# A state space block and an expert FFN on one core: sequences written out, and the FFN's steps in another order

**Profiler page.** One profiled execution on the slowest core, in us unless ns is written; L12 is line 12 of the kernel. 1 busy time (PEld: TensorE's weight loads), 2 busy tenths in 40 slices (PEclk: granted clock), 3 DMA queues, 4 the chain that ended last, 5 costly groups with the idle time before them and its releaser, 6 DMA issues.

```text
span 664.6 us, 12174 instructions
## 1 busy us (share of the span) xinstructions
PE 532.6 (80%) x3390; PEld 362.9 (55%) x3390; DVE 445.0 (67%) x1295; ACT 392.6 (59%) x627; POOL 350.5 (53%) x811
## 2 busy tenths in 40 slices
PE   0887379888988888889888988668579899889991
PEld 0566135555555555556555655546437666666671
DVE  5762437797797697788679779546646656666551
ACT  0865547767776866876676787431255465454551
POOL 5850015647566566575566567556452544354334
PEclk9996679999999999999999999787669999899997
DMA  9300000000000000000000000000055545566421
GB/s 250 89 1 6 16 1 2 10 11 17 18 3 17 20 2 16 18 1 16 18 2 16 18 1 16 16 1 16 23 139 132 143 109 124 130 147 158 130 66 36
DMA packets 35949, 32.57 MB, mean 49 GB/s; under 512 B 7115, under 2 KB 25340, under 8 KB 35899
## 3 DMA queue, kind: packets, MB, share of 16 engines
q1 hardware_dynamic: 34651, 31.53, 18.5%
q10 hardware_dynamic: 1248, 0.48, 0.3%
HBM read 23.05 MB, written 4.65 MB: 42 GB/s over the span
## 4 chain that ended last, share of the span: by engine, by line
PE 36%; DVE 25%; issue 13%; POOL 10%; DMA 9%; ACT 5%; SPq 2%; DVEq 1%; POOLq 1%; ACTq 0%
DVE xbc L976 9%; PE proj L1240 7%; DMA hs<-gates 5%; PE proj L1292 5%; PE ys_bank L1222 4%; PE ys_bank L1313 4%; DVE st L875 4%; DVE LE L964 3%; PE tail_bank L1251 2%; PE ys_bank L1213 2%; DVE mv L879 2%; DMA gates<-LE 2%; POOL xn_tile L780 2%; PE tail_bank L1178 1%; SPq L462 1%
## 5 line engine op out<-in xcount | busy, mean ns | idle before, releaser
L976 DVE SCALAR_TENSOR_TENSOR xbc<-proj,cw,xbc 128x1021 f32<-128x1021 f32 (+2 forms) x90 | 115.1, 1279 | 14.3 <-ACT xbc L564 12.2
L760 POOL TENSOR_TENSOR Xw<-Xdt,dec_all 128x256 f32<-128x256 f32 x56 | 34.5, 616 | 136.1 <-DVE Xdt L957 136.1
L1240 PE MATMUL proj<-xT_all,w_in 128*128 (+1 forms) x180 | 91.4, 632 | 9.8 <-DVE xbc L976 9.1
L553 ACT ACTIVATE LE<-exp_bank 128x1024 f32<-128x1024 f32 x64 | 65.5, 1024 | 29.6 <-PE exp_bank L1193 29.3
L1097 DVE TENSOR_TENSOR xbc<-exp_bank,LE 128x512 f32<-128x512 f32 x64 | 42.7, 687 | 48.5 <-ACT exp_bank L637 47.7
L752 POOL TENSOR_TENSOR LE<-LE,xbc 128x512 f32<-128x512 f32 x56 | 71.4, 1276 | 0.0
L637 ACT ACTIVATE exp_bank<-proj,b 128x512 f32<-128x512 f32 x64 | 42.2, 663 | 41.7 <-PE proj L1292 36.1
L1292 PE MATMUL proj<-xT_all,w 128*128 128x512 f32 x128 | 65.4, 625 | 0.4
L564 ACT ACTIVATE xbc<-proj,cb,cw 128x1024 f32<-128x1024 f32 x30 | 36.1, 1204 | 42.8 <-PE proj L1240 42.8
L1222 PE MATMUL ys_bank<-LE,Xdt 128*64 128x128 f32 x512 | 53.1, 292 | 1.6 <-POOL LE L752 1.3
L1240 PEld LDWEIGHTS proj<-xT_all,w_in 128*128 128x128 f32 x180 | 32.2, 199 | 37.1 <-issue 23.5
(11 more groups left out here) (170 smaller groups left out, 1330.3 us busy)
## 6 DMA issues: line engine op xcount, KB each, us to landing
LE<-gates SPq DMA_DIRECT2D x32, 512.0 KB, 6.3
x_all<-in_u SPq DMA_DIRECT2D x16, 256.0 KB, 5.5
x_all<-on SPq DMA_DIRECT2D x16, 256.0 KB, 2.3
out_dram<-LE SPq DMA_DIRECT2D x16, 256.0 KB, 2.3
csl<-cs_rows SPq DMA_DIRECT2D x48, 4.0 KB
w<-in_W SPq DMA_DIRECT2D x2, 256.0 KB
w_in<-in_in_proj_w ACTq DMA_DIRECT2D x1, 386.0 KB, 5.1
csr<-cs_rows SPq DMA_DIRECT2D x16, 12.0 KB
```

What stands on the lines that cost most here:

```text
L553: nc.scalar.activation(LE[:, k % TPS, :, :], exp_bank[:, :, :], ACT.Exp).then_inc(S["exp_done"], 1)
L976: nc.vector.scalar_tensor_tensor(y, seq_cols[pair_of(s, JOBS.index(c))][:, 0:SEQ - late], cw[:, c, i:i + 1], y, ALU.mult, ALU.add).then_in ...
L1240: last = mm(seq_pair[pair_of(s, k)][:, m, :], w_in[:, col:col + P], xT_all[:, ds(at, MW)] if not isinstance(at, int) else xT_all[:, at:at ...
```

**Timings so far.**

| | before |
|---|---|
| median of 3 runs | 664.58 us (662.02 to 667.81) |
| the profiled execution's own time | 666.69 us |
| its span | 664.6 us |
| granted clock of TensorE, mean over the span | 0.926 |
| busy: TensorE matmul / weight load | 532.6 us (80%) / 362.9 us (55%) |
| busy: VectorE / ScalarE / GpSimd | 445.0 (67%) / 392.6 (59%) / 350.5 us (53%) |
| instructions | 12174 |
| TensorE busy in the 50 us from 240 us (scan, loop) | 44.03 us, clock 1.00 |
| TensorE busy in the 40 us from 600 us (FFN) | 36.75 us, clock 1.00 |
| the chain that ended last, whole span | PE 36%, DVE 25%, issue 13%, POOL 10%, DMA 9%, ACT 5% |

**Reference program.**

```python
x = u
x = x + layernorm(ssd(layernorm(x)))
x = x + layernorm(ffn(layernorm(x)))

def ssd(u):                                   # INTER 256, 4 heads of 64, state 128
    z, xBC, dt = split(u @ in_proj_w)
    xBC = silu(causal_conv1d(xBC, conv_w, conv_b))          # 4 taps, 512 channels
    x, B, C = split(xBC)
    dt = softplus(dt + dt_bias); A = -exp(A_log)
    y = scan_over_tokens(x, dt, A, B, C) + D_param * x      # runs along each sequence
    g = y * silu(z)
    g = g * rsqrt(mean(g * g) + EPS) * norm_w
    return g @ out_proj_w

def ffn(x):                                   # 8 experts of 64, best 2 for each token
    scores = sigmoid(x @ gate_W) * route_scale
    gate = best two scores, divided by their sum, 0 for the other experts
    h = gelu(x @ W1[e] + b1[e]); y = h @ W2[e] + b2[e]
    return sum over e of gate[e] * y + gelu(x @ Ws1 + bs1) @ Ws2 + bs2
```

**Modification.** All eight sequences are written out, so every address and every value that is waited for is a constant, and the calls of settle are gone. The stage tile and its copy are gone: the logits read the turned rows from xT_all, and the semaphore xft_done counts one step a group instead of two. In PAIR the transfer of the rows (shares) stands ahead of the broadcast (gates) of the next group, the second products are put between other first products, and the statistics of a group's result come at the start of the next pair. In FIRST, the list ahead of sequence 0, a few norm, dt and silu steps change places.

```diff
-        stage = sb("stage", [P, MW])
...
         PAIR = [
-            ('reduce', 1), ('tail', 0, 2), ('weigh', 1), ('gates', 0, 1), ('tail', 0, 3), ('newton', -1, 0),
-            ('first', 0, 0, 0), ('second', -1, 1, 0), ('second', -1, 1, 1),
-            ('first', 0, 0, 1),
-            ('first', 0, 0, 2), ('second', -1, 1, 2), ('apply', -1, 0), ('gated', 0, 0, 0),
-            ('first', 0, 0, 3), ('output', -1, 0), ('store', -1, 0), ('gated', 0, 0, 1), ('gated', 0, 0, 2),
-            ('first', 0, 0, 4), ('second', -1, 1, 3), ('stats', -1, 1), ('newton', -1, 1),
-            ('first', 0, 1, 0), ('turn', 1), ('gates_out', 1), ('gated', 0, 0, 3), ('gates', 1, 0), ('shares', 0, 1),
-            ('first', 0, 1, 1),
-            ('first', 0, 1, 2),
-            ('first', 0, 1, 3), ('gated', 0, 1, 0), ('compare', 2), ('apply', -1, 1), ('second', 0, 0, 0),
-            ('gated', 0, 1, 1), ('output', -1, 1), ('tail', 0, 4), ('store', -1, 1),
-            ('first', 0, 1, 4), ('gated', 0, 1, 2), ('second', 0, 0, 1), ('shares', 1, 0), ('keep', 2),
-            ('gated', 0, 1, 3), ('second', 0, 0, 2), ('scores', 0), ('second', 0, 0, 3), ('stats', 0, 0),
+            ('stats', -1, 0), ('gates', 0, 1), ('tail', 0, 2),
+            ('first', 0, 0, 0), ('reduce', 1), ('weigh', 1), ('tail', 0, 3), ('newton', -1, 0),
+            ('first', 0, 0, 1), ('second', -1, 1, 0),
+            ('first', 0, 0, 2), ('second', -1, 1, 1),
+            ('first', 0, 0, 3), ('second', -1, 1, 2), ('gated', 0, 0, 0), ('gated', 0, 0, 1), ('apply', -1, 0),
+            ('output', -1, 0), ('store', -1, 0),
+            ('first', 0, 0, 4), ('turn', 1), ('second', -1, 1, 3), ('gates_out', 1),
+            ('first', 0, 1, 0), ('shares', 0, 1),
+            ('first', 0, 1, 1), ('gated', 0, 0, 2), ('stats', -1, 1), ('newton', -1, 1),
+            ('first', 0, 1, 2), ('gates', 1, 0), ('gated', 0, 0, 3),
+            ('first', 0, 1, 3), ('compare', 2), ('apply', -1, 1), ('gated', 0, 1, 0), ('output', -1, 1),
+            ('gated', 0, 1, 1), ('gated', 0, 1, 2), ('second', 0, 0, 0), ('tail', 0, 4), ('keep', 2),
+            ('store', -1, 1), ('shares', 1, 0), ('scores', 0),
+            ('first', 0, 1, 4), ('gated', 0, 1, 3), ('second', 0, 0, 1), ('second', 0, 0, 2), ('second', 0, 0, 3),
         ]
...
-        def settle(eng):
-
-            eng.sem_inc(S["settled"], 1)
...
             emit(-1, 1, False, True, False)
-            emit(0, 0, True, True, False)
-            with eng.Fori(0, (NSEQ - 2) // 2) as i:
-                emit(i * 2 + 1, 1, True, True, True)
-                emit(i * 2 + 2, 0, True, True, True)
-            if before_scan:
-                before_scan()
-            emit(NSEQ - 1, 1, True, False, True)
+            for n in range(NSEQ):
+                if before_scan and n == NSEQ - 1:
+                    before_scan()
+                emit(n, n % 2, True, n < NSEQ - 1, n > 0)
...
                     if what == "x1":
                         g = (s - k) * 2 + k
                         sp.wait_ge(S["x1_done"], g + 1)
-                        settle(sp)
-                        sp.dma_start(x_all[:, ds(g * MT, MT), :] if not isinstance(g, int)
-                                     else x_all[:, g * MT:(g + 1) * MT, :], on[:, k, :, :]).then_inc(x1_saved[k], 16)
+                        sp.dma_start(x_all[:, g * MT:(g + 1) * MT, :], on[:, k, :, :]).then_inc(x1_saved[k], 16)
...
                         act.wait_ge(S["tr_done"], g + 1)
-                        wait(act, "lg_done", g)
-                        nc.scalar.activation(stage[:, :], tail_bank[:, :], ACT.Copy).then_inc(S["xft_done"], 1)
-                        nc.scalar.activation(xT_all[:, ds(g * MW, MW)] if not isinstance(g, int)
-                                             else xT_all[:, g * MW:(g + 1) * MW], tail_bank[:, :], ACT.Copy
+                        nc.scalar.activation(xT_all[:, g * MW:(g + 1) * MW], tail_bank[:, :], ACT.Copy
                                              ).then_inc(S["xft_done"], 1)
...
-                            dec = dec_all[:, T, :] if isinstance(T, int) else dec_all[:, ds(T, 1), :].rearrange(
-                                "p t h -> p (t h)")
+                            dec = dec_all[:, T, :]
...
-                        wait(pe, "xft_done", 2 * g - 2)
+                        wait(pe, "xft_done", g - 1)
...
-                            pe.wait_ge(S["xft_done"], 2 * g)
+                            pe.wait_ge(S["xft_done"], g)
...
-                        pe.wait_ge(S["xft_done"], 2 * g + 1)
+                        pe.wait_ge(S["xft_done"], g + 1)
                         turned_free(("lg_read", g + 1))
                         for t in range(MT):
                             last = mm(bt_bank[:, 2 * P + t * NE:2 * P + (t + 1) * NE],
-                                      stage[:, tile_of(t)], w_gate[:, :], start=True, stop=True)
+                                      xT_all[:, (g * MT + t) * P:(g * MT + t + 1) * P], w_gate[:, :], start=True, stop=True)
...
                 wait(pe, "gelu_done", g * NF + n - 1)
-                settle(pe)
                 bank = proj_bank[(q * NF + n) % 2]
                 if j < NPAIR:
                     at = g * MW
-                    src = xT_all[:, ds(at, MW)] if not isinstance(at, int) else xT_all[:, at:at + MW]
+                    src = xT_all[:, at:at + MW]
```

More of the change, by code:

```diff
@@ L13, in ssd_moe_block @@
     ALU, ACT = mybir.AluOpType, mybir.ActivationFunctionType
-    ds = bass.ds
     P = 128
@@ L175, in ssd_moe_block @@
         gd = nc.dram_tensor("gates", (NP, PT * NE, P), f32, kind="Internal").ap()
-        names = """settled started first_consts consts consts_cast zeroed fixed_in rows_out
+        names = """started first_consts consts consts_cast zeroed fixed_in rows_out
             p0_chain p0_newton p0_tr p0_evac p0_dt pre_exp pre_dve pre_pe
@@ L194, in wait @@
         def wait(eng, name, value):
-            if isinstance(value, int) and value <= 0:
+            if value <= 0:
                 return
@@ L224, in ssd_moe_block @@
             ('coefs', 0), ('norm', 0), ('norm', 1), ('stats', 0), ('norm', 2), ('turn', 0), ('turn', 1), ('stats', 1),
-            ('coefs', 1), ('norm', 3), ('norm', 4), ('job', 0), ('turn', 2), ('stats', 2), ('turn', 3), ('norm', 5),
-            ('conv', 0), ('norm', 6), ('conv', 1), ('coefs', 2), ('dt', 0), ('turn', 4), ('norm', 7), ('dt', 1),
-            ('job', 1), ('conv', 2), ('dt', 2), ('turn', 5), ('norm', 8), ('turn', 6), ('norm', 9), ('turn', 7),
+            ('coefs', 1), ('norm', 3), ('job', 0), ('turn', 2), ('norm', 4), ('stats', 2), ('turn', 3), ('norm', 5),
+            ('conv', 0), ('norm', 6), ('conv', 1), ('coefs', 2), ('norm', 7), ('dt', 0), ('turn', 4), ('job', 1),
+            ('dt', 1), ('conv', 2), ('dt', 2), ('turn', 5), ('norm', 8), ('turn', 6), ('norm', 9), ('turn', 7),
             ('dt', 3), ('turn', 8), ('job', 4), ('dt', 4), ('conv', 3), ('turn', 9), ('norm', 10), ('dt', 5),
-            ('dt', 6), ('norm', 11), ('coefs', 3), ('job', 2), ('dt', 7), ('turn', 10), ('norm', 12), ('norm', 13),
-            ('conv', 4), ('dt', 8), ('conv', 5), ('turn', 11), ('turn', 12), ('job', 3), ('turn', 13), ('dt', 9),
-            ('stats', 3), ('dt', 10), ('turn', 14), ('conv', 6), ('conv', 7), ('silu', 1), ('dt', 11), ('norm', 14),
+            ('dt', 6), ('norm', 11), ('coefs', 3), ('job', 2), ('dt', 7), ('turn', 10), ('norm', 12), ('conv', 4),
+            ('norm', 13), ('dt', 8), ('conv', 5), ('turn', 11), ('turn', 12), ('job', 3), ('turn', 13), ('dt', 9),
+            ('stats', 3), ('dt', 10), ('turn', 14), ('conv', 6), ('conv', 7), ('dt', 11), ('silu', 1), ('norm', 14),
             ('dt', 12), ('conv', 8), ('norm', 15), ('dt', 13), ('conv', 9), ('conv', 10), ('turn', 15), ('dt', 14),
@@ L318, in pair_of @@
         def pair_of(s, k):
-            return k % 2 if isinstance(s, int) and s < 0 else 0
+            return k % 2 if s < 0 else 0
         def held_by(s, k):
-            if isinstance(s, int) and s < 0:
+            if s < 0:
                 return (s, k - 2)
@@ L327, in held_by @@
                 return (s, k - 1)
-            return (s - 1, NJOB - 2 if isinstance(s, int) and s == 0 else NJOB - 1)
+            return (s - 1, NJOB - 2 if s == 0 else NJOB - 1)
         READY = {"compare": 2, "keep": 2, "reduce": 1, "weigh": 1, "turn": 1, "gates_out": 1}
@@ L418, in load_rows @@
                 to = slice(half * HT, (half + 1) * HT)
-                sp.dma_start(csr[0:3, to, :], cs_rows[:, ds(at, HT * H * P)].rearrange("k (t n) -> k t n", t=HT)
+                sp.dma_start(csr[0:3, to, :], cs_rows[:, at:at + HT * H * P].rearrange("k (t n) -> k t n", t=HT)
                              ).then_inc(cs_in[half], 16)
                 for k in range(3):
-                    src = cs_rows[k, ds(at, HT * H * P)].rearrange("(t h l) -> h t l", t=HT, h=H)
+                    src = cs_rows[k, at:at + HT * H * P].rearrange("(t h l) -> h t l", t=HT, h=H)
```

(41 more changed lines are left out.)

4 lines of the change are left out of this document (removed).

**After the run.**

| | before | changed |
|---|---|---|
| median | 664.57 us (662.02 to 667.81) | 645.1 us (642.77 to 645.86) |
| the profiled execution's own time | 666.69 us | 642.77 us |
| its span | 664.6 us | 640.9 us |
| TensorE matmul / VectorE / ScalarE busy | 532.6 / 445.0 / 392.6 us | 527.3 / 444.0 / 383.7 us |
| instructions | 12174 | 10785 |

A forecast was written before the change was run, and what follows sets the result against it. In the scan loop no engine was full and a chain of waits passed between VectorE, TensorE and ScalarE; in the FFN TensorE was nearly full. 664.6 - 8 (scan) - 8 (FFN) - 1 (copy) = about 648 us, range 635 to 659 us.

The forecast's parts named there:

- The sign: Whole kernel: faster by over 1% at chance 0.88, within 1% at 0.08, slower by over 1% at 0.04.
- the two places: The loop over sequences 1 to 6, about 285 us, and the expert FFN from about 520 us on.
- the main mechanism: Expert FFN: gate rows issued ahead of two broadcasts on their queue should arrive before TensorE asks; most of 10.6 us goes.
- the FFN's term: Expert FFN: most of TensorE's 10.6 us wait for the gate rows goes, some stays; 8 us saved.
- scan term: Loop over sequences 1 to 6: writing it out gives back about 8 us, with 4 and 16 us as ends.
- the handovers between TensorE, ScalarE and VectorE over two banks: Expert FFN: turns between these engines keep some of the 10.6 us wait, leaving 8 us of gain.
- The spreading of the second products among the first ones: Expert FFN: second products of a pair placed among first ones, within the 8 us; no size of its own.
- the loop's seams: Scan loop: a seam costs about 0.9 us, three or four seams about 3 us.
- registers and increments: Scan loop bodies: register arithmetic, address registers and extra semaphore increments cost about 1 us for each of six sequences.
- these 11 points: Scan: "issue" share 19.0% in the loop against 7.9% in sequence 0; body costs taken as a small part of the gap.
- The dropped copy: Copy through the stage tile: ScalarE work, off the chain nearly everywhere; below 1 us.
- The way to a slower kernel: Six written-out bodies each stall 3 us on instruction fetch, FFN order gives nothing: about 675 us; slower by over 1%: 0.04.

**Why the prediction came out right, and where its terms were off.**

The forecast was 648 us with a range of 635 to 659 us, and the changed kernel took 645.1 us: 3.0% faster where 2.5% was forecast. Timed once more, beside the kernel before, it gained 22.0 us (643.4 against 665.3 us). The sign, the two places and the main mechanism held; the size of the FFN's term was too small. The closeness of the total owes something to chance: a scan term a little too large stood beside an FFN term that was too small.

**The main cause is the place of one small transfer in the queue.** Before, the 16 KB of gate rows were issued behind two broadcasts of 512 KB, and TensorE waited for them once in each of six pairs of groups, 10.6 us in all. With that single entry of the list moved and the rest of the kernel as before, the waits for the rows went away and the kernel took 652.0 us beside 665.3 us. In a kernel with the written-out sequences the same move took the time from 654.2 to 643.6 us. The Trainium skill says, in DMA: Bandwidth & Descriptors, Queues, rings and completion order, that each DMA engine consumes the descriptors of one ring in ring order. The trace is in line with that: the rows issued at 584.28 us were there at 590.4 us, and the broadcasts ahead of them, issued from 582.93 us on, land 6.3 us after their issue (median).

**The FFN term, forecast at 8 us, was mis-sized.** Issuing the rows earlier was expected to give back most of the wait, with the handovers between TensorE, ScalarE and VectorE over two banks keeping part of the 10.6 us. They kept nothing: in the six pairs of groups between the first and the 13th output of the FFN, TensorE was idle for 0.25 of 105.54 us, after 11.2 of 120.24 us. The stretch shrank by 14.7 us. Of this 10.9 us is idle time and 3.8 us is busy time. Nearly all of the busy time goes with the clock: in the profile of the kernel before, two of the six pairs had a granted clock of 0.92 and took 18.45 and 19.41 us of TensorE, where the same pairs took 16.61 and 17.80 us at 1.00 in the kernel with only the loop written out. Moved alone among written-out sequences, where both kernels ran at a clock of 1.00, the one entry gave 10.1 us in these pairs and 10.6 us on the medians. That is the size of the term: the whole wait, and not three quarters of it.

**Whether the slower clock is part of the effect stays open.** Two kernels with the same waits (the old FFN list with the sequences written out, with and without the increments and the copy) had a clock of 1.00 in all six pairs, so the waits do not always bring it. But the 18 executions of the kernel before that were timed beside the experiments spread from 662.4 to 670.3 us. The two at a mean granted clock of 0.933 took 662.4 and 663.5 us, and the four at 0.921 or 0.922 took 669.0 to 670.3 us. The four executions of it with the one entry moved took 651.3 to 652.4 us, at 0.927 to 0.930. Their gain of 13.3 us on the medians is more than the 10.6 us of waits, and the difference may be stretches at a slower clock that came less often. Four executions, and one profile of each kernel, do not show it.

**The spreading of the second products among the first ones** was expected to help the same term. It is a second remedy for the same wait: with the rows issued late it saved 7.1 us of the pairs by itself, and with the rows issued early 0.3 us.

**The scan term, forecast at 8 us, held.** In the profiles the six sequences of the loop lost 6.7 us, and the scan as a whole 6.9 us. Written out alone, with all else as before, they lost 5.2 us, and the kernel took 662.4 us beside 667.1 us. The forecast of 3 us for the loop's seams was above what was found: the two inner seams cost 0.7 to 1.0 us each, and the entry and the exit cannot be told from the body. The 1 us a sequence forecast for registers and increments was near: the bodies cost 0.5 to 0.7 us each, and the copy and the increments 0.25 us more. The chain of waits had 19.0% of time in which an engine waited for nothing visible in the loop, and 7.9% in sequence 0. Taking only a small part of these 11 points as the gain was right, since 11 points of 285 us would have been 32 us. The Trainium skill says, in Runtime: NRT & Kernel Launch, Instruction fetch mechanics, that a taken branch out of the fetched window forces a fetch before execution can go on. The trace is in line with that at the seam, where VectorE started 0.62 us after what it waited for and 0.03 us with the loop written out, but no run here separates the fetch from the branch itself or from the registers that are set there.

**The dropped copy, forecast at below 1 us,** took 8.9 us of ScalarE's busy time away. Together with the increments it is worth 1.6 us in the scan; which of the two it is was not tried, and so it stays open whether the term held.

**The way to a slower kernel,** a stall of 3 us for instructions in each written-out sequence, did not happen. Five of the six sequences took 46.67 us each to within 0.01 us, while the instruction queues moved 0.70 MB in place of 0.55 MB.

**What the dropped increments, the dropped copy and the new list ahead of sequence 0 are worth together stays open.** Between the kernel with only the loop written out and the one that has all of the change but the FFN list, the medians went from 662.4 to 654.2 us, by 8.2 us, more than the loop's own 4.7 us. The two profiles account for 5.9 us of it: 1.6 us in the six sequences, 2.4 us in the six FFN pairs (118.4 against 115.9 us, both at a clock of 1.00), 1.5 us ahead of sequence 0, where single profiles differ by as much, and 0.4 us elsewhere. The FFN has no such copy, so its part would be the increments, but with the rows issued first the like two kernels took 106.8 and 105.9 us, only 0.9 us apart. The forecast priced these parts at 1 us for the copy and at a share of the 1 us a sequence, and nothing for the FFN; none of the three was tried alone. Why the clock of two pairs fell in one execution of the kernel before is open as well.

**What to carry to other kernels.**

Where a nearly full engine waits for a small transfer, look first at what stands ahead of it in its queue: issuing the urgent 16 KB ahead of two broadcasts that nobody needs yet brought no new wait on TensorE and was worth 2% of this kernel (652.0 us against 665.3 us). When such a wait is all that keeps the engine from being full, count the whole of it as the gain, and do not add the gain of a second remedy for the same wait. Writing out a hardware loop whose bodies are 95 us long gave 0.7% (0.4 to 1.1%); marks that both kernels have (one instruction in each sequence or pair) price such a change better than shares of a chain.

**What the runs showed of the hardware.**

- The 16 KB transfer took about 6 us behind two broadcasts of 512 KB on the same queue; the broadcasts themselves landed 6.3 us after their issue (median of all 32) in the kernel before, and 6.5 us with the one entry moved. Letting the small one pass delayed the large ones by some tenths of a us at most (6.0 against 6.4 us for the like two kernels with the sequences written out), and TensorE did not wait for them.
- The granted clock of TensorE was 0.92 in two of six FFN pairs in the profile of the kernel before and 1.00 in every pair of four other kernels with the old order of products, two of which had the same waits, 10.3 and 12.3 us. Comparing busy times of one stretch between two executions needs the clock beside it.
- The stretches repeat closely: sequence 0 took 22.10 or 22.11 us in all eight profiles, and the loop, once written out, 279.0 to 279.2 us in all kernels without the copy. Differences of 0.3 us in a stretch of the scan can be read, where the median of the same kernel moved between 664.6, 665.3 and 667.1 us from one set of runs to the next. For the FFN pairs that holds only at the same granted clock.
